# Block 2's convolution turned round, four images in three products, and the block norms in batches

## The edit

- The convolution is turned round. The weighed images are now the stationary operand and the bump tables stream, so that the output comes with channels on the partitions and no copy and transpose back are needed. Pixels lie on the partitions as 64 pixels (four rows) twice, once for each of two bumps. A group of four rows streams only the output rows that it can reach (`GROUPS`).
- 96 channels fill 96 of 128 columns of the stationary operand; the other 32 take a third of the channels of a fourth image. So in the first three quads four images are done in three products, and ScalarE gathers the fourth image (`pick_fourth`). The last quad takes four products.
- The normalised image is written twice (`normalise2`), and there are twice as many transposes, each with both copies.
- The norms of blocks 1 to 3 are done for two pairs at a time for pairs 0 to 5, and singly for pairs 6 and 7.
- Block 3 keeps the results of units 0 and 1 in the two halves of one tile, so that the gap takes two products instead of three.
- The order of work on every engine and the table of banks are written anew; six more warm-up products (results unused) stand in TensorE's order; the last additions of pairs 0, 2 and 3 move behind the last gates.

```diff
+PQ = 3
+NH = NPT // 2
+GROUPS = ((1, 0, 13), (0, 0, 9), (2, 3, 16), (3, 7, 16))
 NF = P8 * (P8 // 2 + 1)
 HID2 = C // 2
...
 
+        def batch(p):
+
+            return p // 2 if p < 6 else p - 3
+
+        def batched(m):
+
+            return slice(2 * m, 2 * m + 2) if m < 3 else slice(m + 3, m + 4)
+
         def img(t):
...
-            def means(b, p):
-                pe.wait_ge(s[f"add{b}_done"], p + 1)
-                pe.wait_ge(s[f"squares{b}_done"], p + 1)
-                freed(pe, f"means{b + 1}", p)
-                mm(own(f"means{b + 1}", p)[0:C, 0:4], w("group768", 0, C), sums[:, b, p, :], start=True, stop=True
+            def means(b, m):
+                n = batched(m).stop
+                pe.wait_ge(s[f"add{b}_done"], n)
+                pe.wait_ge(s[f"squares{b}_done"], n)
+                freed(pe, f"means{b + 1}", m)
+                moving = sums[:, b, batched(m), :].rearrange("p a n -> p (a n)")
+                mm(own(f"means{b + 1}", m)[0:C, 0:moving.shape[1]], w("group768", 0, C), moving, start=True, stop=True
                    ).then_inc(s[f"means{b + 1}_done"], 1)
 
...
             def transpose_v2(p):
                 pe.wait_ge(s["v2_done"], p + 1)
-                freed(pe, "v2", p)
-                for ci in range(2):
-                    for i in range(NP):
-                        at, o = i * PIX + ci * HALF, (ci * NP + i) * C
-                        last = nc.tensor.transpose(own("v2", p)[:, o:o + C], v2[p % 2][:, at:at + HALF],
+                for i in range(NP):
+                    freed(pe, "v2", 2 * p + i)
+                    for g in range(4):
+                        last = nc.tensor.transpose(own("v2", 2 * p + i)[:, g * C:(g + 1) * C], v2[p % 2][:, i, g, :, :].rearrange("p a b -> p (a b)"),
                                                    w("ident", 0, C)[:, 0:C])
                 last.then_inc(s["v2_back"], 1)
 
-            def convolve(p, co):
-                if co == 0:
-                    if p == 0:
+            def convolve(q, k):
+                if k % 2 == 0:
+                    if q == 0 and k == 0:
                         pe.wait_ge(s["bumps_done"], 1)
-                    freed(pe, "conv", p)
-                for j, (n, ci) in enumerate([(n, ci) for n in range(NPT) for ci in range(2)]):
-                    if co == 0 and j in (0, NPT):
-                        pe.wait_ge(s["xw_done"], 2 * p + 1 + j // NPT)
-                    r = P8 * (1 + co - ci)
-                    last = mm(own("conv", p)[:, co * NP * C:(co + 1) * NP * C],
-                              bumps[:, n, r:r + P8, :].rearrange("p a b -> p (a b)"),
-                              xw[p % 2][:, n, ci, :, :].rearrange("p a b -> p (a b)"), start=j == 0, stop=j == 2 * NPT - 1)
-                if co == 1:
+                    freed(pe, "conv", 2 * q + k // 2)
+                packed = q < PQ
+                pe.wait_ge(s["xw_done"], 4 * q + 4 if packed else 4 * q + k + 1)
+                m = 128 if packed else C
+                for j, (g, a, _) in enumerate(GROUPS):
+                    for h in range(NH):
+                        b = H if j == 0 and h == 0 else GROUPS[j][2]
+                        last = mm(own("conv", 2 * q + k // 2)[0:m, k % 2 * PIX + a * W:k % 2 * PIX + b * W], xw[q % 2][:, k, g, h, 0:m],
+                                  bumps[:, h, a - 4 * g + PAD2:b - 4 * g + PAD2, :].rearrange("p a b -> p (a b)"),
+                                  start=j == 0 and h == 0, stop=j == 3 and h == NH - 1)
+                if k % 2 == 1 or packed and k == 2:
                     last.then_inc(s["conv_done"], 1)
-
-            def transpose_convolved(p):
-                pe.wait_ge(s["y_pix_done"], p + 1)
-                freed(pe, "back", p)
-                for i in range(NP):
-                    for co in range(2):
-                        at = i * PIX + co * HALF
-                        last = nc.tensor.transpose(own("back", p)[0:C, at:at + HALF], y_pix[p % 2][:, co, i, :], w("ident"))
-                last.then_inc(s["back_done"], 1)
 
...
-            def gap_product(g, u):
-                pe.wait_ge(s["prod_done"], gated(3 * g + u, 1))
-                if u == 0:
+                mm(own("out", 5 + i)[0:C, 0:PIX], w("wmain")[half(2), :], prod[1][half(2), at], start=True, stop=True).then_inc(s["out_done"], 1)
+
+            def gap_product(g, k):
+                pe.wait_ge(s["prod_done"], gated(3 * g + 1 + k, 1))
+                if k == 0:
                     freed(pe, "gap", g)
-                last = mm(own("gap", g)[0:C, :], w("wgap")[:, u * C:(u + 1) * C], prod[u][:, :],
-                          start=u == 0, stop=u == 2)
-                if u == 2:
+                rows = slice(MID * k, 128)
+                last = mm(own("gap", g)[0:C, :], w("wgap")[rows, k * C:(k + 1) * C], prod[k][rows, :],
+                          start=k == 0, stop=k == 1)
+                if k == 1:
                     last.then_inc(s["gap_done"], 1)
...
             warm_up(0, 4)
...
+            filter_table()
+            warm_up(4, 1)
+            warm_up(5, 1)
+            warm_up(6, 1)
+            warm_up(7, 1)
             scan(0)
...
+            block1_products(0)
+            warm_up(8, 1)
             block1_products(1)
+            warm_up(9, 1)
...
+            means(0, 2)
+            convolve(0, 0)
+            convolve(0, 1)
+            means(1, 1)
+            convolve(0, 2)
+            means(0, 3)
+            means(0, 4)
...
+            convolve(3, 3)
...
-            def square_moments(b, p):
-                act.wait_ge(s[f"means{b + 1}_done"], p + 1)
-                bk = own(f"means{b + 1}", p)
-                f(mean[:, b, p, :], bk[0:C, 0:2], ACT.Copy, scale=-1.0)
-                f(msq[:, b, p, :], bk[0:C, 0:2], ACT.Square).then_inc(s[f"msq{b + 1}_done"], 1)
+            def square_moments(b, m):
+                act.wait_ge(s[f"means{b + 1}_done"], m + 1)
+                at = batched(m)
+                bk = own(f"means{b + 1}", m)[0:C, 0:4 * (at.stop - at.start)].rearrange("p (a n) -> p a n", n=4)[:, :, 0:2]
+                f(mean[:, b, at, :], bk, ACT.Copy, scale=-1.0)
+                f(msq[:, b, at, :], bk, ACT.Square).then_inc(s[f"msq{b + 1}_done"], 1)
 
...
-            def copy_convolved(p):
-                act.wait_ge(s["conv_done"], p + 1)
-                after(act, "back_done", p - 1)
-                f(y_pix[p % 2][:, :, :, :].rearrange("p a b c -> p (a b c)"), own("conv", p)[:, 0:2 * NP * C], ACT.Copy
-                  ).then_inc(s["y_pix_done"], 1)
+            def pick_fourth(q):
+                act.wait_ge(s["conv_done"], 2 * q + 2)
+                after(act, "add2_done", 2 * q)
+                for k in range(3):
+                    last = f(late[32 * k:32 * k + 32, :], own("conv", 2 * q + k // 2)[C:128, k % 2 * PIX:(k % 2 + 1) * PIX], ACT.Copy)
+                last.then_inc(s["fourth_done"], 1)
...
             def normalise2(p):
-                act.wait_ge(s["shift2_done"], p + 1)
+                act.wait_ge(s["shift2_done"], batch(p) + 1)
                 after(act, "v2_back", p - 1)
                 for i in range(NP):
-                    last = f(v2[p % 2][:, i * PIX:(i + 1) * PIX], xs[:, image(p, i)], ACT.Identity,
+                    twice = xs[:, image(p, i)].rearrange("p (g n) -> p g n", g=4).unsqueeze(2).broadcast_to([C, 4, 2, 64])
+                    last = f(v2[p % 2][:, i, :, :, :], twice, ACT.Identity,
                              bias=shift[:, 1, p, i:i + 1], scale=rstd[:, 1, p, i:i + 1])
                 last.then_inc(s["v2_done"], 1)
 
...
-            def factors(b, p):
-                pool.wait_ge(s[f"var{b + 1}_done"], p + 1)
-                tt(rstd[:, b, p, :], var[:, b, p, :], w("mhalf", 0, C)[:, 0:2], ALU.pow).then_inc(s[f"rstd{b + 1}_done"], 1)
-                pool.wait_ge(s[f"rstd{b + 1}_done"], p + 1)
-                tt(shift[:, b, p, :], mean[:, b, p, :], rstd[:, b, p, :], ALU.mult).then_inc(s[f"shift{b + 1}_done"], 1)
+            def factors(b, m):
+                at = batched(m)
+                roots = w("mhalf", 0, C)[:, 0:2 * (at.stop - at.start)]
+                flat = "p a n -> p (a n)"
+                pool.wait_ge(s[f"var{b + 1}_done"], m + 1)
+                tt(rstd[:, b, at, :].rearrange(flat), var[:, b, at, :].rearrange(flat), roots, ALU.pow).then_inc(s[f"rstd{b + 1}_done"], 1)
+                pool.wait_ge(s[f"rstd{b + 1}_done"], m + 1)
+                tt(shift[:, b, at, :].rearrange(flat), mean[:, b, at, :].rearrange(flat), rstd[:, b, at, :].rearrange(flat), ALU.mult
+                   ).then_inc(s[f"shift{b + 1}_done"], 1)
...
             def add2(p):
-                dve.wait_ge(s["back_done"], p + 1)
+                q, a = p // 2, p % 2
+                dve.wait_ge(s["conv_done"], p + 1)
+                parts = [own("conv", p)[0:C, i * PIX:(i + 1) * PIX] for i in range(NP)]
+                if q < PQ and a == 1:
+                    dve.wait_ge(s["fourth_done"], q + 1)
```

(253 more changed lines are left out.)

603 lines of the change are left out of this document (217 added, 386 removed), and 14 rows, old and new, of tables (BANK, FREE).

## The program it belongs to

```python
def _gn(v, G=32, eps=1e-05):
    B_, C_, H_, W_ = v.shape
    g = v.reshape(B_, G, C_ // G, H_, W_)
    m = jnp.mean(g, axis=(2, 3, 4), keepdims=True)
    s = jnp.var(g, axis=(2, 3, 4), keepdims=True)
    return ((g - m) / jnp.sqrt(s + eps)).reshape(v.shape)
...
# block 2: a depthwise 11 x 11 convolution; its kernels are sums of four "bumps"
def _make_kernels(weight_coord, radius, weights):
    ...
    d = jax.nn.relu(1.0 - jnp.abs(diff).sum(axis=2) / radius)
    kernels = jnp.matmul(weights, d.reshape(1, N_POINTS, K * K)).reshape(PLANES, K, K)
    kernels = jnp.flip(jnp.transpose(kernels, (0, 2, 1)), axis=1)
    return kernels
...
out = lax.conv_general_dilated(x, kernels[:, None, :, :], window_strides=(1, 1), padding=[(5, 5), (5, 5)], feature_group_count=96)
...
# block 3, after its 8 x 8 spectra and a 3 x 3 depthwise convolution
g = jax.nn.gelu(x1, approximate=False) * x2
return jnp.einsum('bchw,oc->bohw', g, w_out)
...
x = x + _L0_conv_ref(_gn(x), ...)
x = x + _L1_conv_ref(_gn(x), ...)
x = x + _L2_conv_ref(_gn(x), ...)
x = x + _L3_conv_ref(_gn(x), ...)
```

## Where the time went without the edit

| | before |
|---|---|
| time, median of 3 | 173.04 us (172.13 to 173.07) |
| the profiled execution's time, its span | 172.75 us, 170.8 us |
| TensorE matmul busy | 155.5 us (91% of the span) |
| VectorE busy | 137.8 us (81%) |
| ScalarE busy | 108.7 us (64%) |
| GpSimd busy | 63.7 us (37%) |
| chain of waits that ended last | PE 64%, ACT 14%, DVE 10%, issue 4%, POOL 3%, DMA 3% |
| largest line of the chain | L536, the convolution's matmuls: 25% |

### One profiled run, no edit

One profiled execution on the slowest core, in us unless ns is written; L12 is line 12 of the kernel. 1 busy time (PEld: TensorE's weight loads), 2 busy tenths in 40 slices (PEclk: granted clock), 3 DMA queues, 4 the chain that ended last, 5 costly groups with the idle time before them and its releaser, 6 DMA issues.

```text
span 170.8 us, 2980 instructions
## 1 busy us (share of the span) xinstructions
PE 155.5 (91%) x848; PEld 115.1 (67%) x848; DVE 137.8 (81%) x387; ACT 108.7 (64%) x373; POOL 63.7 (37%) x116
## 2 busy tenths in 40 slices
PE   6999189999899998999999999999999999998662
PEld 3446066767666763979788967998989996634130
DVE  0587994548789997999865997998999964999983
ACT  3075477999999797988989777927444366412110
POOL 8073659199655345339235523240022004000000
PEclk9999858999999999999999999999999999999999
DMA  5990180021121100000000000000100001110023
GB/s 138 296 274 22 33 111 16 21 41 24 33 34 35 33 4 2 0 0 4 0 0 6 0 2 0 0 4 0 46 0 4 0 0 37 57 46 4 2 74 110
DMA packets 7816, 6.46 MB, mean 38 GB/s; under 512 B 5012, under 2 KB 6228, under 8 KB 7800
## 3 DMA queue, kind: packets, MB, share of 16 engines
q1 hardware_dynamic: 7800, 6.27, 15.5%
HBM read 3.12 MB, written 1.57 MB: 27 GB/s over the span
## 4 chain that ended last, share of the span: by engine, by line
PE 64%; ACT 14%; DVE 10%; issue 4%; POOL 3%; DMA 3%; SPq 1%; DVEq 0%; ACTq 0%; POOLq 0%
PE bank L536 25%; PE bank L392 6%; PE bank L557 4%; DVE conv L1520 4%; PE bank L513 3%; PE bank L514 3%; PE bank L564 3%; PE bank L572 3%; DMA lines<-strip 3%; ACT pixel_squares L824 3%; PE bank L584 2%; PE bank L499 2%; PE bank L603 2%; PE bank L548 2%; ACT vh L812 2%
## 5 line engine op out<-in xcount | busy, mean ns | idle before, releaser
L536 PE MATMUL bank<-xw,bumps 128*128 128x192 f32 x256 | 44.5, 328 | 0.0
L1174 POOL TENSOR_TENSOR rstd<-var,weights 96x2 f32<-96x2 f32 x24 | 21.0, 874 | 56.7 <-DVE var L1430 56.7
L536 PEld LDWEIGHTS bank<-xw,bumps 128*128 128x128 f32 x256 | 41.4, 190 | 0.8 <-issue 0.5
L1502 DVE SCALAR_TENSOR_TENSOR conv<-tpad,weights,conv 128x528 f32<-128x528 f32 x32 | 24.5, 765 | 0.6
L869 ACT ACTIVATE squared<-xs 96x256 f32<-96x256 f32 x48 | 19.4, 408 | 7.2 <-DVE xs L1424 5.6
L1464 DVE TENSOR_TENSOR xw<-bank,weights 128x768 f32<-128x768 f32 x16 | 14.5, 949 | 2.1 <-PE bank L536 1.1
L1163 POOL TENSOR_SCALAR xs<-xs,rstd0p,shift 96x256 f32<-96x256 f32 x16 | 11.6, 736 | 5.7 <-ACT vh L812 5.7
L913 ACT ACTIVATE v<-xs,shift,rstd 96x256 f32<-96x256 f32 x16 | 8.7, 591 | 4.9 <-POOL shift L1176 4.9
L392 PE MATMUL bank<-blank 128*128 128x512 f32 x14 | 9.7, 830 | 1.3 <-POOL blank L1129 1.3
L488 PEld LDWEIGHTS bank<-h,g2t 128*96 128x96 f32 x64 | 8.2, 177 | 3.1 <-issue 1.6
L1170 POOL TENSOR_TENSOR ln_rstd<-ln_var,weights 128x8 f32<-128x8 f32 x4 | 8.0, 1997 | 5.6 <-DVE ln_var L1387 5.6
(11 more groups left out here) (156 smaller groups left out, 347.4 us busy)
## 6 DMA issues: line engine op xcount, KB each, us to landing
xs<-x_channels SPq DMA_DIRECT2D x4, 384.0 KB, 7.3
out_channels<-xs SPq DMA_DIRECT2D x7, 192.0 KB, 2.1
seq<-gu SPq DMA_DIRECT2D x16, 32.0 KB, 2.1
lines<-strip SPq DMA_DIRECT2D x4, 128.0 KB, 4.1
weights<-weights_packed SPq DMA_DIRECT2D x1, 493.5 KB, 10.2
weights<-weights_packed SPq DMA_DIRECT2D x1, 349.5 KB, 5.2
weights<-weights_packed SPq DMA_DIRECT2D x1, 336.5 KB, 7.1
weights<-weights_packed SPq DMA_DIRECT2D x1, 315.0 KB, 6.3
```

What stands on the lines that cost most here:

```text
L536: last = mm(own("conv", p)[:, co * NP * C:(co + 1) * NP * C], bumps[:, n, r:r + P8, :].rearrange("p a b -> p (a b)"), xw[p % 2][:, n, ci, ...
L1174: tt(rstd[:, b, p, :], var[:, b, p, :], w("mhalf", 0, C)[:, 0:2], ALU.pow).then_inc(s[f"rstd{b + 1}_done"], 1)
L1502: last = stt(acc, src, weights, acc, ALU.mult, ALU.add)
```

## Expected

The prediction took TensorE to bound 50 to 150 us, with VectorE close behind. TensorE's terms summed to minus 13.2 us, about half counted: 173.0 - 7 = 166.0 us, range 161.5 to 170.5.

## On the chip

New time over old: 0.968, so faster.

| | before | changed |
|---|---|---|
| time, median of 4 | 172.58 us (171.99 to 173.07) | 169.00 us (166.73 to 181.3) |
| ratio to before | | 0.968, 95% interval 0.962 to 0.974 |
| the profiled execution's time, its span | 172.75 us, 170.8 us | 167.36 us, 165.5 us |
| TensorE matmul busy | 155.5 us | 147.8 us |
| VectorE, ScalarE, GpSimd busy | 137.8, 108.7, 63.7 us | 135.9, 110.1, 54.0 us |

A forecast was written before the change was run, and what follows sets the result against it.

The forecast's parts named there:

- TensorE's terms: TensorE, 50 to 150 us: savings and costs of its instruction groups, convolution minus 10.2 us the largest, summing to minus 13.2 us.
- the two warm-ups in the stretch: TensorE, near the start of the stretch from 50 us: two of six extra warm-ups, four instructions of 0.52 us, plus 2.1.
- the means: TensorE's products of the means for the norms: from 24 to 15, 18 of 48 instructions fewer, minus 2.3 us.
- the gap: TensorE's gap products: two of six go, 4 of 12 instructions, minus 2.1 us.
- The forward transposes: TensorE, 50 to 150 us: the forward transposes double, plus 4.1 us.
- All on the path as long as TensorE bounds.: TensorE, 50 to 150 us: the whole minus 13.2 us of work lies on the path while TensorE bounds.
- Of the 13.2 us I count about half: Stretch from 50 to 150 us: of 13.2 us less TensorE work, 7 us shows in the time.
- VectorE's 87 us: VectorE, 50 to 150 us: it keeps nearly all its work, so the stretch cannot go under about 87 us.
- the way to end slower: Norms and quads: VectorE and TensorE wait in turn, 7 us of TensorE idle, ending at 175 us; slower by over 1%: 0.06.
- Batched norms: Norms done for two pairs: nine small variances fewer on VectorE, and fewer means on TensorE, minus 2.3 us.
- The last 21 us: End of the kernel, VectorE busy for 17.0 us: keeps its chain, no gain counted.
- The first 50 us: Start of the kernel: should win little from smaller bump tables.

## Afterwards

### Why the prediction came out right, and which of its steps did not

The prediction was 166.0 us (161.5 to 170.5), faster, and 167.1 us by the ratio is inside it. The main cause of the measured 5.5 us is TensorE's shorter work in the convolution, in a stretch that TensorE bounds: with 11.2 us of it put back into the changed kernel it took 177.7 us instead of 167.4, which is slower than the kernel before (172.4). The shorter convolution needs the rest of the change to be worth this: in the old order 9.0 us less gave 1.2 us. Which part of the rest it needs (the order, the banks, the batches, the earlier start of block 0) was tried for the batches' operations alone.

- **TensorE's terms.** The prediction added up the busy times of groups of instructions. The convolution was forecast at 34.3 us from 18,928 columns and measured at 34.1. The transposes back went (4.8), the two warm-ups in the stretch took 2.0 us for 2.1, the means saved 1.9 for 2.3, the gap 1.6 for 2.1, of which only 1.0 lies in the stretch. The forward transposes were mis-sized: 64 took 6.6 us, so they cost 2.5 us more and not 4.1. The sum is 14.2 us, where 13.2 were forecast. But groups overlap at their ends: from 50 us to the last long block (pair 6's tap product, at 150.2 us before and 143.2 after) they sum to 116.1 us before, where TensorE was busy for 99.3. Its busy time there fell by 11.8 us, and that includes 5.0 us (by groups) of block 0's products that had moved ahead of 50 us, so the change itself took off less than either sum.
- **"All on the path as long as TensorE bounds."** Borne out in the new order (10.3 of 11.2 us came back), not in the old one. There TensorE was busy for 99% of 100 us, and still 9.0 us less convolution gave 1.2 us, and with the transposes back left out too, 14 us less, it was 1.6 us. A busy share of 99% in a fixed order says that no wait shows on TensorE, not what the next limit is. The Trainium skill says in Perfetto Trace Analysis, section Identifying the Most-Contended Engine, that matmul busy time is a poor measure of how close a kernel is to its limit, and that the busy share of weight loads and the rate of useful work are better. Here the weight loads were busy for 81% of that stretch before, and 71% after; no run here tests whether that share foretells what a cut is worth.
- **"Of the 13.2 us I count about half", because VectorE's 87 us are a floor.** The size came out and the reason did not, so that much is luck. With 5.9 us of VectorE's work left out ahead of the last 19 us, the changed kernel took 168.0 us, no less. Of the 11.8 us, 4.8 were lost as TensorE's own idle time between 50 us and the last long block (5.7 us against 0.9), and 1.7 behind it. The prediction had named waits for all four images of a quad and for two pairs of a norm as the way to end slower. In the trace the wait for the weighed images ends 1.2 us of the idle time, 1.7 with a product of block 1 held up while VectorE weighs; waits inside block 0 end 2.0 us. Undoing any of them was not tried.
- **Batched norms** were counted as nine small variances and 2.3 us of TensorE. With the same batches done operation by operation the kernel took 170.1 us, 2.7 us more. Up to 1.5 us of this can be TensorE's own extra products (5.7 against 4.2 us); the rest goes to the other small operations and the chains through them, which the prediction had at nothing, and was not taken apart.
- **The last 21 us were to keep their chain.** They grew from 20.6 to 22.3 us. VectorE was busy for 18.3 us of them, 1.5 more than before: five additions of whole pairs stand in a row of 3.08 us after the last gates, three of them moved there from earlier. That this row is the cause is read from the trace and was not tried.
- **The first 50 us** were put at little. TensorE had done more of block 0 by 50 us (48 gate instructions instead of 24) in spite of four more warm-ups there: its clock was 1.00 where it had been 0.93, and it idled for 3.4 us where it had idled for 7.7. So 5.0 us of block 0's products were out of the stretch. Part of that came back as waits between 50 and 104 us; how much of the 5.5 us stems from here was not tried, and it is the main rival to the new order as what lets the shorter convolution pay.

Not settled is what holds the old order at 171 us once TensorE's work is shorter. VectorE is part of it (the shorter convolution and 5.9 us less VectorE work together gave 3.1 us, more than their sum), and the rest is spread over waits of under a microsecond.

### What to carry to other kernels

In a program whose engines each follow a written order, the saving on the busiest engine is only worth what the order can take up: 9.0 us less in the convolution brought 1.2 us in the old order, and 11.2 us put back cost 10.3 us in the new one. Test a saving in both directions, taking work off the old kernel and putting it back into the new one, since one of them alone would have named the wrong cause here. Add up an engine's own busy time in the stretch rather than that of its groups, which overlap. A larger unit of work (four images, two pairs) saves operations, but look for the pair of stretches in which first one engine and then the other is half idle.

### What the runs showed of the hardware

TensorE with less to do came with a slower kernel. With half of the convolution left out, TensorE was busy for 2.69 of 6 us and then got 1.2 GHz for 8 us, and all four executions were slower than the changed kernel's usual 167.4 us (172.2 to 182.4 us). The Trainium skill's page TensorE: Matmul & The Clock Gate, Part 1, says that a clock gate halves TensorE's clock when the engine has been less busy; the trace agrees in both levels.

The changed kernel can lose its clock too. Its first profiled execution took 181.3 us with a clock of 0.895, and this is a part of its windows:

```profile
20.00:30.00 10.00, 10.00 (x37) 7.90 (x36) 4.88 (x14) 5.37 (x35) 0.00 (x0) 0.50 0.48 68
...
60.00:70.00 10.00, 9.22 (x33) 4.96 (x32) 6.38 (x22) 6.67 (x30) 4.11 (x7) 0.67 0.13 24
```

Most of this was lost early. The clock was at or near half from 12 to 36 us, and TensorE came to its wait for the scan's transfer 10.9 us later than in the profile at full clock (its next product starts at 61.4 us, there at 50.5). From 60 to 62 us it was busy for 1.22 of 2 us, from 64 to 70 us the clock was 0.50, and by 73 us it was 14.0 us behind, which is the whole difference of the spans (179.5 and 165.5). At full clock it waits in the same place (1.45 of 2 us busy from 50 to 52 us) without losing its clock. So the idle time in the overlapped stretch can be charged with some 3 us of the 14. The early loss has a smaller counterpart in the kernel before, whose clock was 0.66 from 20 to 30 us in its usual profile. Three of nine executions of the changed kernel had a clock under 0.96 (171.1, 180.5 and 181.3 us); of forty executions of the kernel before on the three chips of the experiments, five had, at 174.5 to 175.1 us. That is too few to say that the changed kernel is hit more often, but when it was, it lost up to 14 us.

GpSimd's power took less than twice as long for twice the width: 0.87 us in the mean of 24 of 96 x 2 elements before, 1.30 us of nine of 96 x 4 after. One shape varies much, from 0.69 to 1.75 us for those 24.
